# Convolution taps computed beside the second feed-forward stage, with the tap index split 32 i + j

## What was changed

The work of `conv_kernel` is cut in two. `ConvTaps` makes `f` and `g`; its ScalarE and VectorE parts are called from the second feed-forward stage, a portion for each of the eight sequences. For that, this stage is written out as eight bodies in place of a hardware loop. The DMA loads of the convolution's tables are issued at the start of this stage, and the semaphores are cleared ahead of it, not behind it. The tap index is split 32 i + j, so that `g` has 32 powers and `f` 16 factors for each mode. `conv_spectra` is a new block behind the feed-forward stage: TensorE sums over the modes with 32-column weights, each of four column groups taking four of the factors, and then forms the spectra as before. The row scales of the convolution stage (`RowScales`, their instructions as before) are in this same block.

```diff
-def ffn_stage(nc, core, bf, tag, again):
+def ffn_stage(nc, core, bf, tag, beside=None):
...
+        def pairs(eng, body):
+            if beside:
+                for b2 in range(B // 2):
+                    body(b2)
+            else:
+                with eng.Fori(0, B // 2) as b2:
+                    body(b2)
+
+        @block.sync
+        def _(sp):
+            if beside:
+                beside.load(sp)
+            else:
                 bf.keep(sp)
...
+                    if beside:
+                        beside.scalar(nc, act, 2 * b2 + u)
                     for k in range(KD):
                         act.wait_ge(tr_done, at(KD, k + 1))
                         nc.scalar.activation(xnT[:, u, k, :], psT[k][:], ACT.Identity).then_inc(xnT_done, 1)
...
             def body(b2):
                 for u in range(2):
+                    if beside:
+                        beside.vector(nc, dve, 2 * b2 + u)
                     for j in range(TPB):
...
+NJ = 32
+NI = S // NJ
...
+class ConvTaps:
...
+    def scalar(self, nc, act, n):
...
+        if n == 2:
+            act.wait_ge(self.vec, self.PHASES)
+            a(v[:, self.MAG, :], v[:, self.DR, :], ACT.Exp).then_inc(self.act_n, 1)
+            a(f[:, 1, :], f[:, 1, :], ACT.Exp).then_inc(self.act_n, 1)
+            a(self.g_mag, self.g_mag, ACT.Exp).then_inc(self.act_n, 1)
+            a(v[:, self.SIN, :], v[:, self.FR, :], ACT.Sin, scale=2 * PI).then_inc(self.act_n, 1)
+            a(v[:, self.ABS, :], v[:, self.FR, :], ACT.Abs).then_inc(self.act_n, 1)
+            a(f[:, 2, :], f[:, 0, :], ACT.Sin, scale=2 * PI).then_inc(self.act_n, 1)
+            a(f[:, 3, :], f[:, 0, :], ACT.Abs).then_inc(self.act_n, 1)
...
+        if n == 3:
+            a(g_re[:], g_im[:], ACT.Abs).then_inc(self.act_n, 1)
+            act.wait_ge(self.act_n, 12)
+            a(g_im[:], g_im[:], ACT.Sin, scale=2 * PI).then_inc(self.act_n, 1)
+            a(g_re[:], g_re[:], ACT.Sin, scale=-2 * PI, bias=self.half_pi[:]).then_inc(self.act_n, 1)
...
+    def vector(self, nc, dve, n):
...
+        if n == 1:
+            step(nc.vector.memset(self.half_pi[:], PI / 2))
+            dve.wait_ge(self.loaded, 48)
+            dve.wait_ge(self.act_n, self.EXPS)
...
+            step(tt(f3[0], over_i(TURN), ix, ALU.mult))
+            step(ts(f[:, 1, :], f[:, 0, :], ROUND, -ROUND, ALU.add, ALU.add))
+            step(tt(f[:, 0, :], f[:, 0, :], f[:, 1, :], ALU.subtract))
+            step(tt(f3[1], over_i(DR), ix, ALU.mult))
+            jx = spread(idx[:, 0:NJ], [P, NMT, NJ], 1)
+            step(tt(self.g_im[:], over_j(TURN), jx, ALU.mult))
+            step(ts(self.g_re[:], self.g_im[:], ROUND, -ROUND, ALU.add, ALU.add))
+            step(tt(self.g_im[:], self.g_im[:], self.g_re[:], ALU.subtract))
+            step(tt(self.g_mag, over_j(DR), jx, ALU.mult))
+            assert self.steps == self.PHASES
+        if n == 2:
+            dve.wait_ge(self.act_n, self.ROOTS)
...
+        if n == 3:
+            cmul(self.f_re[:], self.f_im[:], over_i(NRE), over_i(NIM), f3[3], f3[2], f3[0], f3[1])
+            step(ts(self.f_im[:], self.f_im[:], -1.0, None, ALU.mult))
+        if n == 4:
+            dve.wait_ge(self.act_n, self.POWERS)
+            step(tt(self.g_im[:], self.g_im[:], self.g_mag, ALU.mult))
+            step(tt(self.g_re[:], self.g_re[:], self.g_mag, ALU.mult))
+        if n in (5, 6):
+            q = n - 5
+            for c in range(CPT):
+                dst = self.fm[:, q].rearrange("p t (i c) -> p t i c", c=CPT)[:, :, :, c]
+                step(ts(dst, (self.f_re, self.f_im)[q][:], self.chan[:, c:c + 1], None, ALU.mult))
...
+def conv_spectra(nc, core, lc, ck, scales_tag):
...
+        strip = lambda r: slice(r * NJ, (r + 1) * NJ)
+
+        @block.tensor
+        def _(pe):
+            pe.wait_ge(ck.vec, ck.TAPS)
+            for t in range(NMT):
+                h, o = t // HT, t % HT * NI
+                for r in range(NI // TPB):
+                    for q, g in ((0, ck.g_re), (1, ck.g_im)):
+                        last = nc.tensor.matmul(psK[strip(r), h, o:o + NI], g[:, t, :],
+                                                ck.fm[:, q, t, r * NI:(r + 1) * NI], start=(q == 0), stop=(q == 1))
+                if t % HT == HT - 1:
+                    last.then_inc(k_ps, 1)
+            pe.wait_ge(lc.loaded, 64)
+            pe.wait_ge(kT_done, 2 * TPB)
...
+        @block.scalar
+        def _(act):
+            scales.scalar(nc, act)
...
+            scales.vector(nc, dve)
             for h in range(2):
+                dve.wait_ge(k_ps, h + 1)
+                dst = kT[:, :, h * D // 2:(h + 1) * D // 2].rearrange("p k (t c) -> p k t c", c=CPT)
+                src = psK[:, h, :].rearrange("p (t k c) -> p k t c", k=TPB, c=CPT)
+                for k in range(TPB):
+                    nc.vector.tensor_copy(dst[:, k], src[:, k]).then_inc(kT_done, 1)
...
-            ffn_stage(nc, core, bf, "f2", True)
-        core.clear_semaphores()
-        with ExitStack() as conv_ctx:
-            lc = LongConv(nc, core, conv_ctx)
-            conv_kernel(nc, core, lc, (fwd, inv, conv_wt, conv_bias), modes, index, chan)
-            row_scales(nc, core, "r4")
+            core.clear_semaphores()
+            lc = LongConv(nc, core, ffn_ctx, (fwd, inv, conv_wt, conv_bias))
+            with ExitStack() as taps_ctx:
+                ck = ConvTaps(nc, core, taps_ctx, lc, (modes, index, chan))
+                ffn_stage(nc, core, bf, "f2", ck)
+                conv_spectra(nc, core, lc, ck, "r4")
             conv_stage(nc, core, lc, "c1")
```

More of the change, by code:

```diff
@@ L105, in _, with __init__, scalar, vector @@
                 nc.vector.bn_stats(core.bn[:, t, :], core.X[:, t, :])
+class RowScales:
+    def __init__(self, core, tag, ctx):
+        self.core = core
+        self.mv_done = core.sem(f"{tag}_mv_done", ctx)
+        self.root_done = core.sem(f"{tag}_root_done", ctx)
+        self.rstd_done = core.sem(f"{tag}_rstd_done", ctx)
+    def scalar(self, nc, act):
+        core = self.core
+        act.wait_ge(self.mv_done, 1)
+        nc.scalar.activation(core.rstd[:], core.mv[:, :, 1], ACT.Sqrt, bias=core.eps[:]).then_inc(self.root_done, 1)
+    def vector(self, nc, dve):
+        core = self.core
+        for t in range(NT):
+            last = nc.vector.bn_aggr(core.mv[:, t, :], core.bn[:, t, :])
+        last.then_inc(self.mv_done, 1)
+        dve.wait_ge(self.root_done, 1)
+        nc.vector.reciprocal(core.rstd[:], core.rstd[:]).then_inc(self.rstd_done, 1)
+        dve.wait_ge(self.rstd_done, 1)
+        nc.vector.scalar_tensor_tensor(core.shift[:], core.mv[:, :, 0], -1.0, core.rstd[:], ALU.mult, ALU.mult)
 def row_scales(nc, core, tag):
     with ExitStack() as ctx:
-        mv_done = core.sem(f"{tag}_mv_done")
-        root_done = core.sem(f"{tag}_root_done")
-        rstd_done = core.sem(f"{tag}_rstd_done")
+        scales = RowScales(core, tag, ctx)
         block = ctx.enter_context(nc.Block())
@@ L117, in _ @@
         def _(act):
-            act.wait_ge(mv_done, 1)
-            nc.scalar.activation(core.rstd[:], core.mv[:, :, 1], ACT.Sqrt,
-                                 bias=core.eps[:]).then_inc(root_done, 1)
+            scales.scalar(nc, act)
         @block.vector
         def _(dve):
[L124 to L131, removed]
+            scales.vector(nc, dve)
 class Butterfly:
@@ L149, in __init__ @@
         self.kept = core.sem("bf_kept")
-        self.back = [core.sem(f"bf_back{i}") for i in range(2)]
+        self.back = [nc.alloc_semaphore(f"bf_back{i}") for i in range(2)]
         self.up_d = nc.dram_tensor("bf_up_dram", [P, KD, HID], F32).ap()
@@ L293, in ffn_stage @@
         block = ctx.enter_context(nc.Block())
-        if not again:
-            @block.sync
-            def _(sp):
+        def pairs(eng, body):
[10 more added lines that the diff above has]
+            else:
                 bf.keep(sp)
@@ L301, in _, with body @@
         def _(pe):
-            if again:
+            if beside:
                 for n in range(2):
                     pe.wait_ge(bf.back[n], 16)
-            with pe.Fori(0, B // 2) as b2:
+            def body(b2):
                 for u in range(2):
@@ L332, in _, with body @@
                         last.then_inc(y_ps, 1)
+            pairs(pe, body)
         @block.scalar
         def _(act):
-            with act.Fori(0, B // 2) as b2:
+            def body(b2):
                 for u in range(2):
@@ L352, in _, with body @@
                                              bias=bf.bias_h[:, m:m + 1]).then_inc(h_done, 1)
+            pairs(act, body)
         @block.vector
         def _(dve):
-            with dve.Fori(0, B // 2) as b2:
+            def body(b2):
                 for u in range(2):
+                    if beside:
+                        beside.vector(nc, dve, 2 * b2 + u)
                     for j in range(TPB):
@@ L370, in _ @@
                         nc.vector.bn_stats(core.bn[:, t, :], core.X[:, t, :])
```

(235 more changed lines are left out.)

## What the kernel has to compute

```python
dt = jnp.exp(log_dt)[:, None]
A = -jnp.exp(log_A_real) + 1j * A_imag          # (256, 32)
dtA = A * dt
C = (C_real + 1j * C_imag) * (jnp.exp(dtA) - 1.0) / A
t = jnp.arange(length, dtype=jnp.float32)
vand = jnp.exp(dtA[:, :, None] * t)
K = 2.0 * jnp.einsum('dn,dnl->dl', C, vand).real
```

## Baseline

| quantity | before |
| --- | --- |
| median of 3 runs | 3043.1 us (3041.64 to 3046.7) |
| the profiled execution | 3052.61 us, span 3051.0 us |
| PE busy | 2435.0 us (80%) |
| DVE busy | 1671.5 us (55%) |
| ACT busy | 1412.6 us (46%) |
| mean granted TensorE clock | 0.891 |

### One profiled run, no edit

The page is one execution under the profiler, slowest core; times in us unless marked ns, Lnnn a source line. Parts: engine busy times, 40 slices in busy tenths (PEclk is TensorE's granted clock), DMA queues, the critical chain, the costliest instruction groups (busy, mean ns, idle before and its releaser), DMA issues. The chain is left out here.

```text
span 3051.0 us, 57725 instructions
## 1 busy us (share of the span) xinstructions
PE 2435.0 (80%) x19712; PEld 1674.2 (55%) x19712; DVE 1671.5 (55%) x4248; ACT 1412.6 (46%) x2128; POOL 1128.2 (37%) x1163
## 2 busy tenths in 40 slices
PE   5955666668996798888889879975797868998876
PEld 3534555555664355554555545654566645666665
DVE  5666777762113667677677521117453447667643
ACT  3521222223231587777778833325111356666732
POOL 3329999900002465566556500000362012122210
PEclk9977787878998799999999989995798979999989
DMA  4554445520001211111111100000000000000001
GB/s 145 152 162 127 133 139 147 144 62 32 0 0 34 70 61 45 52 60 48 57 49 50 36 14 0 0 29 0 1 1 8 0 26 1 0 0 0 1 1 55
DMA packets 158387, 147.93 MB, mean 48 GB/s; under 512 B 21040, under 2 KB 141104, under 8 KB 155120
## 3 DMA queue, kind: packets, MB, share of 16 engines
q1 hardware_dynamic: 138432, 105.55, 11.5%
q0 software_dynamic: 3456, 23.07, 2.2%
q10 hardware_dynamic: 16304, 16.83, 1.9%
HBM read 100.55 MB, written 40.63 MB: 46 GB/s over the span
## 5 line engine op out<-in xcount | busy, mean ns | idle before, releaser
L1468 POOL TENSOR_SCALAR a_dist<-a_dist,a_mq 128x512 f32<-128x512 f32 x512 | 354.9, 714 | 153.0 <-ACT a_mq L1421 153.0
L1506 DVE TENSOR_SCALAR_CACHE_REDUCE a_dist<-a_ring 128x512 f32<-128x512 f32 x512 | 332.4, 686 | 107.3 <-PE a_ring L1183 105.7
L1411 ACT ACTIVATE a_pT<-a_psT 128x1024 f32<-128x1024 f32 x256 | 257.8, 1023 | 124.2 <-PE a_psT L1195 117.4
L1195 PE MATMUL a_psT<-ident,a_dist 128*128 128x128 f32 x2048 | 278.1, 285 | 17.9 <-ACT a_pT L1411 17.9
L1405 ACT ACTIVATE a_dist<-a_dist 128x2048 f32<-128x2048 f32 x128 | 237.0, 1902 | 85.6 <-DVE a_dist L1506 85.3
L1195 PEld LDWEIGHTS a_psT<-ident,a_dist 128*128 128x128 f32 x2048 | 246.4, 147 | 50.6 <-issue 21.1
L366 DVE TENSOR_TENSOR X<-f_psY,X 128x256 f32 x64 | 27.2, 425 | 410.3 <-PE f_psY L330 410.3
L1183 PE MATMUL a_ring<-a_stack 102*128 102x512 bf16 x512 | 188.8, 406 | 77.7 <-DVE a_dist L1506 33.6
L323 PE MATMUL f_psH<-f_xnT,bf_up 128*128 128x512 f32 x512 | 227.7, 603 | 11.7 <-ACT f_xnT L348 11.7
L330 PE MATMUL f_psY<-bf_down,f_h 128*128 128x256 f32 x1024 | 225.3, 381 | 12.4 <-ACT f_h L351 12.4
L330 PEld LDWEIGHTS f_psY<-bf_down,f_h 128*128 128x128 f32 x1024 | 193.2, 190 | 51.3 <-ACT f_h L351 25.7
(11 more groups left out here) (366 smaller groups left out, 5425.2 us busy)
## 6 DMA issues: line engine op xcount, KB each, us to landing
a_stack<-a_parts_dram SPq DMA_DIRECT2D x384, 64.0 KB
a_parts_dram<-a_parts SPq DMA_DIRECT2D x32, 384.0 KB, 2.5
bf_w<-in_up_w_dram POOLq DMA_DIRECT2D x10, 1024.0 KB, 7.7
bf_w<-in_down_w_dram POOLq DMA_DIRECT2D x10, 1024.0 KB, 8.0
ds_nbg<-tok_nbk ACTq DMA_DIRECT2D x128, 64.0 KB
X<-in_x_dram SPq DMA_DIRECT2D x2, 2048.0 KB, 11.0
feat_v<-di_part SPq DMA_DIRECT2D x16, 256.0 KB, 2.6
tok_nbk<-di_nbk SPq DMA_DIRECT2D x16, 256.0 KB, 3.0
```

Of the source, the lines that this page charges most:

```text
L1195: last = turn(psT[:, u % 2, kb, q * P:(q + 1) * P], dist[:, g % 2, i, q, k * P:(k + 1) * P], core.ident[:])
L1411: a(pT[:, u // 2, u % 2], psT[:, u % 2], ACT.Exp).then_inc(exp_done, 1)
L1468: last = nc.gpsimd.tensor_scalar(d, d, -1.0, mq[:, g % 2, i, q:q + 1], ALU.mult, ALU.add)
L1506: ts(dist[:, gg % 2, i, q, :], ps[:], 1e-12, 3.0e38, ALU.max, ALU.min, accum_out=mq[:, gg % 2, i, q:q + 1]).then_inc(ring_out, 1)
```

## On the chip

Run time went down by 2.8%.

| quantity | before | after |
| --- | --- | --- |
| median | 3044.9 us (3041.64 to 3051.19, 4 runs) | 2962.65 us (2946.77 to 2972.35, 4 runs) |
| ratio, 95% interval | | 0.9722 (0.9671 to 0.9774) |
| profiled execution, its span | 3052.61 us, 3051.0 us | 2955.61 us, 2953.8 us |
| PE / DVE / ACT busy | 2435.0 / 1671.5 / 1412.6 us | 2369.5 / 1644.0 / 1382.1 us |

The account below looks back on a forecast made before the run. It took the exposed stretch between the stages as the cost, with TensorE pacing the feed-forward stage: 58.5 us (mode sums 40, spectra 13.5, small terms) replace 126.1, so 3043.1 - 68 gives 2975 us, range 2952 to 2994.

Parts of the forecast that it names:

- Before, all 126 us between the stages were exposed, and the portions fit into the idle times: Between feed-forward and convolution: 126.1 us exposed; hidden work fits VectorE's 18.79 us and ScalarE's 11.22 us idle per sequence.
- The estimates of 14 us of VectorE and 10 us of ScalarE for the largest portions: In the second feed-forward stage: largest portions take 14 us of VectorE and 10 us of ScalarE, so TensorE keeps the pace.
- The fear that the portions would hold up TensorE: Feed-forward stage: portions overrun idle times and delay TensorE by more than 68 us in all, giving 3060 us; slower 0.02.
- Mode sums of about 40 us, a figure between 28 and 54: New mode sums on TensorE, 1,024 records: between 28 us from delta-scan matmuls and 54 us from weight loads at half clock.
- the lowest bound used, 0.027: Mode sums: 0.027 us per record at half clock, from the delta scan's 32-column matmuls, 3.30 us for 121 records.
- the bound of 28 us: Mode sums: low estimate of 28 us for 1,024 records at the delta scan's 0.027 us each.
- The clock mostly at half, since so few columns move: TensorE in the new mode sums: clock mostly at half because few columns move, within the estimate of about 40 us.
- Clearing the semaphores costs 2 us in its new place: Clearing of semaphores, moved ahead of the feed-forward stage: neutral, its 2 us counted in the 58.5 us sum as lying elsewhere.
- The rest, about 16.5 us for copies, spectra and changes of block: Between the stages, besides mode sums: last copies 1 us, spectra 13.5 us, two block changes of 1 us each.

## Afterwards

### Why the prediction was right on the gain and wrong on the mode sums

The forecast was 2975 us, 68 less than before; measured were 2962.65 us, 82.25 less. The main cause of the gain is that the chain which makes `f` and `g` left the path. VectorE and ScalarE now do it while they would wait for TensorE in the second feed-forward stage. With that chain put back behind the stage, and nothing else changed, the kernel took 3013.6 us in place of 2962.65, and the stretch between the two stages (from the feed-forward's last statistics to the convolution's first normalization) was 98.9 us in place of 43.6. That is 55.3 of the 82.6 us that the stretch lost. By the trace, the other 27.3 us come from the mode sums, 27.4 us where they were 55.3, and from the row scales beside them, whose block had taken 3.5 us; no run changes the split of the tap index alone. Against them stands about 5 us by which the unhidden chain ahead of the sums is longer in the new form (55.7 us for 51.0).

- **Before, all 126 us between the stages were exposed, and the portions fit into the idle times.** Right. The stage took 249.0 us before and 248.7 after with 43.0 us more of VectorE in it. The estimates of 14 us of VectorE and 10 us of ScalarE for the largest portions came out at 14.0 (1824.96 to 1838.99) and 9.3 (1842.40 to 1851.7), with 4.78 and 3.31 us of waiting for TensorE left. The fear that the portions would hold up TensorE did not come true.
- **Mode sums of about 40 us, a figure between 28 and 54.** Wrong, and this term is 12.3 of the 14 us between the 68 forecast and the 82.25 measured: they took 27.7 us. The step that failed is that weight loads and column groups set the pace at half clock, so that time goes with the number of columns. Between gaps a record took 0.0145 us at half clock (1.86 us for 128) and 0.0103 at full (1.39 us for 135), less than the lowest bound used, 0.027. That bound was read from matmuls of the delta scan with 32-column weights but 64 moving columns, where the new ones move 16. What made 27.7 us of it were seven gaps, 12.7 us in all, one after each 256 instructions. That the result meets the bound of 28 us is luck: the mean of 0.027 us for a record is here half work and half gap. With the same number of matmuls in hardware loops, over 16 of the 64 tiles, the sums took 12.9 us and the gap time was 0.2 us. With the groups in turn they took 27.8 us, so the order of the groups was no part of it.
- **The clock mostly at half, since so few columns move.** Right as a fact, a mean of 0.57 over the sums, but the reason is not borne out: the looped sums moved as many columns and ran at 1.00 throughout. In the sums the clock had nearly no effect. The written-out ones took 27.6 us with a start at full clock and, behind the separate block for `f` and `g`, 27.4 us with 0.50 throughout; the looped ones took 12.9 us at full clock and 14.1 us with a start at half. The first gap, 2.4 us long, came while the clock stood at 1.00, so it was not made by the clock. The clock fell after it, and that cost time in the spectra: their matmuls took 13.54 us at a mean clock of 0.78, much as before (13.48), and 11.10 us at 1.00 behind the looped sums.
- **Clearing the semaphores costs 2 us in its new place.** Too much. The step from the row scales ahead of the feed-forward stage to its first normalization grew only from 1.95 to 2.1 us, as a table load of ScalarE dropped out of it.
- **The rest, about 16.5 us for copies, spectra and changes of block.** Right in sum, 16.0 us: copies and spectra took 15.4 for 14.5, the two changes of block 0.3 us each for 1.

That the gaps are waits for instructions is read from four things together: the queue's eight packets for 2,048 instructions, bursts of one packet's size, the start of each further burst 1.3 to 1.5 us after a packet's end, and the end of the gaps when the instructions were looped, also with a start at half clock. The loops read fewer tiles as well, and no run changes that alone; but operands would not explain gaps in step with the packets. Nor does the recording of the trace explain them, as it holds as many records of the looped sums. The Trainium skill, in "Runtime: NRT & Kernel Launch", section "Instruction fetch mechanics", warns of a fetch stall where a branch leaves the pages that are held; here loops were quicker than straight code, with one gap of 0.2 us in 12.9.

### What to carry to other kernels

Work that depends on parameters alone can go beside a stage bound by TensorE, portion by portion, if each portion is smaller than the idle time of its engine in one turn; the room is read from that stage's waits, here at least 18.47 us of VectorE in each of the eight sequences and 11.22 of ScalarE in seven of them. When a matmul becomes so short that a record takes 0.01 to 0.015 us, count the instructions too: 2,048 written-out ones took 27.6 us, and as many executed in loops 12.9. Estimated from the 3.5 to 3.8 us between bursts, gaps are to be expected where 256 written-out instructions take less than that, 14 to 15 ns each. A loop whose operands need not move, or fewer and wider matmuls, is worth a try there; no run here is such a form of the whole sums.

### What was not expected of the hardware

- TensorE ran out of instructions: 256 were executed in 1.4 us at full clock and 1.9 us at half, and the next ones began 3.5 to 3.8 us after the last batch had begun.
- 32-column weight loads and 16-column matmuls in four column groups ran at a granted clock of 1.00 for all 12.9 us when they came without gaps. Started without gaps behind a pause, they ran at 0.50 up to 2108.0 and at 1.00 from there on (sums from 2102.5 to 2116.6). With gaps of 1.5 to 2.4 us the clock fell to 0.50 in the second burst and stayed there through all later ones.
